# Zeros written by GpSimd, dummy matmuls from the outset, attention tile 0 in fp16 parts, and new instruction orders

### What does this kernel compute?

```python
x = x + attn(layernorm(x))        # q,k,v projections; window softmax; @ Wo + bo
# attention: scores = q . k_win (64 keys); probs = softmax; out = probs . v_win
x = x + ffn(layernorm(x))
# ffn: probs = softmax(x @ router_w.T + router_b); top 6, renormalised -> gate
#      out = sum_e (x @ expert_w[e]) * gate[:, e]
```

### Which lines change?

- GpSimd writes the zeros of wp (in two memsets, with a semaphore of their own) in place of VectorE; ScalarE's first activation waits for the memset of warm only.
- The dummies (F) multiply a tile of ones in fp32r, one matmul of 512 columns each instead of two bf16 ones of 256, and start when VectorE has written the ones; they write the bank that the next step is to use. 12 stand ahead of T 0, one behind it, and two later.
- WHOLE is empty: PV of tile 0 runs in fp16 and bf16 parts as the other tiles do, with the rounding (PH) on ScalarE and the subtraction (PL) on GpSimd.
- The expert loads 4 to 7 are issued only once MT 1 is done.
- All five lists of tags are laid out anew.

```diff
-WHOLE = (0,)
+WHOLE = ()
 SP_ORDER = [
-    ("EL", 0), ("EL", 1), ("EL", 2), ("EL", 3), ("WOL", 0), ("XRL", 0), ("ROWS", 0), ("EL", 4), ...
+    ("EL", 0), ("EL", 1), ("EL", 2), ("EL", 3), ("WOL", 0), ("XRL", 0), ("ROWS", 0), ("HOLD", 2), ("EL", 4), ...
 ACT_ORDER = [
-    ("WQ", 0), ("WQ", 1), ("TC", 0), ("Q", 0), ("E", 0), ("Q", 1), ("TC", 1), ("E", 2), ("E", 6), ("RW", 0), ("VT", 0), ("ST", 0), ("E", 7), ("Q", 2),
+    ("WQ", 0), ("TC", 0), ("RW", 0), ("WQ", 1), ("Q", 0), ("Q", 1), ("VT", 0), ("TC", 1), ("E", 2), ("Q", 2), ("E", 1), ("V2", 0), ("E", 5), ("ST",
+    0), ("E", 6), ("VT", 1), ("TC", 2), ("PH", 0), ("E", 4), ("Q", 3), ("ST", 1), ("E", 0), ("PH", 1), ("V2", 1), ("E", 7), ("VT", 2), ("Q", 4), ("Q",
 DVE_ORDER = [
-    ("LA", 0), ("LV", 0), ("LA", 1), ("LV", 1), ("WK", 0), ("LX", 0), ("LX", 1), ("LA", 3), ("TC", 0), ("LA", 2), ("LA", 4), ("LV", 3), ("LV", 2),
+    ("LA", 0), ("LV", 0), ("LA", 1), ("LV", 1), ("WK", 0), ("LX", 0), ("LX", 1), ("TC", 0), ("WK", 1), ("EX", 0), ("LA", 4), ("K", 0), ("LA", 2),
 PE_ORDER = [
-    ("F", 14), ("T", 0), ("Q", 0), ("K", 0), ("Q", 1), ("S", 0), ("T", 1), ("VT", 0), ("K", 1), ("MT", 0), ("SF", 0), ("K", 2), ("ST", 0), ("K", 3),
-    ("Q", 2), ("S", 1), ("T", 2), ("VT", 1), ("Q", 3), ("S", 2), ("MT", 1), ("PV", 0), ("S", 3), ("K", 4), ("Q", 4), ("SF", 1), ("MT", 2), ("ST", 1),
+    ("F", 0), ("F", 1), ("F", 2), ("F", 3), ("F", 4), ("F", 5), ("F", 6), ("F", 7), ("F", 8), ("F", 9), ("F", 10), ("F", 11), ("T", 0), ("F", 12),
+    ("K", 0), ("Q", 0), ("Q", 1), ("S", 0), ("K", 1), ("T", 1), ("VT", 0), ("MT", 0), ("S", 1), ("Q", 2), ("K", 2), ("SF", 0), ("ST", 0), ("VT", 1),
+    ("K", 3), ("MT", 1), ("T", 2), ("S", 2), ("Q", 3), ("K", 4), ("SF", 1), ("ST", 1), ("MT", 2), ("VT", 2), ("Q", 4), ("S", 3), ("PV", 0), ("Q", 5),
+    ("SF", 2), ("ST", 2), ("K", 5), ("MT", 3), ("PV", 1), ("SF", 3), ("ST", 3), ("Q", 7), ("VT", 3), ("S", 4), ("Q", 6), ("OT", 0), ("MT", 4), ("S",
+    5), ("F", 13), ("WO", 0), ("PV", 2), ("SF", 4), ("ST", 4), ("PV", 3), ("MT", 5), ("S", 6), ("OT", 1), ("X2T", 0), ("WO", 1), ("SF", 5), ("ST", 5),
...
+                if kind == "HOLD":
+                    sp.wait_ge(mt_full, k)
...
+            for g in range(GROUPS):
+                nc.gpsimd.memset(wp[:, g, :, :], 0.0).then_inc(wp_zero, 1)
...
-            act.wait_ge(zeroed, 1)
+            act.wait_ge(warm_up, 1)
...
+            nc.vector.memset(hot[:, :].bitcast(F32), 1.0).then_inc(hot_up, 1)
+            nc.vector.memset(warm[:, :], 0.0).then_inc(warm_up, 1)
             nc.vector.memset(mv1[:, 4, :], 1.0)
-            nc.vector.memset(warm[:, :], 0.0)
...
-            nc.vector.memset(wp[:, :, :, :], 0.0)
...
-            pe.wait_ge(ident_up, 1)
+            pe.wait_ge(hot_up, 1)
...
                 if kind == "F":
-                    unit = ident[:, :].bitcast(BF16)
-                    for h in range(2):
-                        nc.tensor.matmul(e_ps[:, 0, h * 2 * P:(h + 1) * 2 * P], unit[:, 0:P], unit, start=True, stop=True)
+                    ones = hot[:, :].rearrange("p (a n) -> p a n", a=1).broadcast_to([P, 4, P])
+                    nc.tensor.matmul(next_bank(n_step), hot[:, :], ones, start=True, stop=True)
```

More of the change, by code:

```diff
@@ L86 @@
 SP_ORDER = [
-    ("EL", 0), ("EL", 1), ("EL", 2), ("EL", 3), ("WOL", 0), ("XRL", 0), ("ROWS", 0), ("EL", 4), ("EL", 5), ("EL", 6), ("EL", 7), ("Y", 0), ("Y", 1),
-    ("Y", 2), ("Y", 3),
+    ("EL", 0), ("EL", 1), ("EL", 2), ("EL", 3), ("WOL", 0), ("XRL", 0), ("ROWS", 0), ("HOLD", 2), ("EL", 4), ("EL", 5), ("EL", 6), ("EL", 7), ("Y",
+    0), ("Y", 1), ("Y", 2), ("Y", 3),
 ]
 POOL_ORDER = [
[4 rows of a table removed]
[4 rows of a table added]
 ]
 ACT_ORDER = [
[6 rows of a table removed]
[7 rows of a table added]
 ]
 DVE_ORDER = [
[13 rows of a table removed]
[13 rows of a table added]
 ]
 PE_ORDER = [
[10 rows of a table removed]
[10 rows of a table added]
 ]
@@ L190, in build @@
         we_l = sb("we_l", [P, EXPERTS, KC, DIM], F32R)
+        hot = sb("hot", [P, P], F32R)
         ident = sb("ident", [P, P], F32)
@@ L253, in build @@
         e_high, e_low_dve, e_low_pool = sem("e_high"), sem("e_low_dve"), sem("e_low_pool")
-        zeroed = sem("zeroed")
+        zeroed, hot_up, warm_up, wp_zero = sem("zeroed"), sem("hot_up"), sem("warm_up"), sem("wp_zero")
         ones_up, ident_up, masks_up, upper_up = sem("ones_up"), sem("ident_up"), sem("masks_up"), sem("upper_up")
@@ L458, in _ @@
                     act.wait_ge(w_loaded[k], 16)
-                    act.wait_ge(zeroed, 1)
+                    act.wait_ge(wp_zero, 1 + k)
                     nc.scalar.activation(wp[:, k, :, P:GW].rearrange("p c (b n) -> p c b n", n=QB)[:, :, :, ROW_K:ROW_K + HD],
@@ L598, in _ @@
                     dve.wait_ge(w_loaded[k], 16)
-                    dve.wait_ge(zeroed, 1)
+                    dve.wait_ge(wp_zero, 1 + k)
                     own = wp[:, k, :, 0:P].rearrange("p c (b n) -> p c b n", n=QB)
@@ L803, in _, with next_bank @@
             late_before = [[t for t in E_RING if E_RING.index(t) % 2 == n][-1] for n in range(2)]
-            for tag in PE_ORDER:
+            def next_bank(n):
+                tag = next(t for t in PE_ORDER[n:] if t[0] not in ("F", "ST"))
+                if tag in M_RING:
+                    wait_misc(tag)
+                    return misc_bank(tag)
+                if tag in A_RING:
+                    wait_a(tag)
+                    return a_ps[:, 0, :]
+                if tag in E_RING or tag in LATE_RING:
+                    wait_e(tag)
+                    return e_bank(tag)
+                return misc[:, 0, :]
+            for n_step, tag in enumerate(PE_ORDER):
                 kind, k = tag
@@ L813, in _ @@
                 if kind == "F":
-                    unit = ident[:, :].bitcast(BF16)
-                    for h in range(2):
-                        nc.tensor.matmul(e_ps[:, 0, h * 2 * P:(h + 1) * 2 * P], unit[:, 0:P], unit, start=True, stop=True)
+                    ones = hot[:, :].rearrange("p (a n) -> p a n", a=1).broadcast_to([P, 4, P])
+                    nc.tensor.matmul(next_bank(n_step), hot[:, :], ones, start=True, stop=True)
                 if kind == "T":
                     at = 0
+                    pe.wait_ge(ident_up, 1)
                     for n in CHUNK_ROWS[k]:
```

### What did one profiled run look like?

The page is one execution under the profiler, slowest core; times in us unless marked ns, Lnnn a source line. Parts: engine busy times, 40 slices in busy tenths (PEclk is TensorE's granted clock), DMA queues, the critical chain, the costliest instruction groups (busy, mean ns, idle before and its releaser), DMA issues.

```text
span 108.6 us, 2579 instructions; the slowest of 8 cores (104.2 to 108.6 us)
## 1 busy us (share of the span) xinstructions
PE 97.8 (90%) x926; PEld 76.9 (71%) x926; DVE 69.9 (64%) x214; ACT 47.5 (44%) x101; POOL 53.8 (50%) x64
## 2 busy tenths in 40 slices
PE   2994999839999999979999999999999989999970
PEld 1764867629768857648768888888888858888860
DVE  5847876623756604969883899707569857937571
ACT  4040639319087548694037670834340245063300
POOL 4276400304904990779800188598409316916630
PEclk9999999997699679999999999999999999999998
DMA  2999999983000000000000000000000000100003
GB/s 71 156 243 299 302 333 259 273 216 118 0 0 6 0 0 0 6 3 0 6 0 0 6 6 0 0 0 0 0 6 0 0 0 0 48 0 0 0 11 134
DMA packets 3035, 6.80 MB, mean 63 GB/s; under 512 B 336, under 2 KB 1616, under 8 KB 3024
## 3 DMA queue, kind: packets, MB, share of 16 engines
q1 hardware_dynamic: 3024, 6.65, 21.8%
HBM read 6.12 MB, written 0.52 MB: 61 GB/s over the span
## 4 chain that ended last, share of the span: by engine, by line
PE 67%; DMA 10%; DVE 8%; issue 5%; SPq 4%; ACT 4%; DVEq 0%
PE a_ps L937 22%; PE e_ps L937 11%; DMA we_raw<-ew 10%; PE e_ps L843 6%; PE a_ps L882 4%; PE a_ps L860 4%; PE misc L892 3%; PE misc L911 3%; ACT prob L498 3%; DVE acc L732 2%; PE e_ps L832 2%; PE a_ps L874 2%; PE misc L866 2%; SPq L372 1%; DVE gate L579 1%
## 5 line engine op out<-in xcount | busy, mean ns | idle before, releaser
L427 POOL TENSOR_TENSOR we_l<-we_raw,we_h 128x512 fp32r<-128x512 f32 x8 | 10.1, 1268 | 16.6 <-ACT we_h L493 16.6
L937 PE MATMUL a_ps<-we_h,x_h 128*128 128x512 f32 x40 | 16.4, 410 | 0.0
L937 PE MATMUL a_ps<-we_l,x_h 128*128 128x512 f32 x40 | 15.7, 392 | 0.0
L937 PE MATMUL a_ps<-we_h,x_l 128*128 128x512 f32 x40 | 15.6, 391 | 0.0
L434 POOL TENSOR_TENSOR prob_l<-prob,prob_h 128x1024 f16<-128x1024 f32 x6 | 13.1, 2175 | 4.5 <-ACT prob_h L504 4.5
L445 POOL TENSOR_TENSOR acc_p<-acc_p,tmp 128x512 f32<-128x512 f32 x8 | 10.4, 1294 | 8.7 <-ACT tmp L532 8.5
L732 DVE SCALAR_TENSOR_TENSOR acc<-a_ps,gate,acc 128x256 f32<-128x256 f32 x19 | 9.2, 483 | 5.7 <-PE a_ps L937 4.9
L843 PE MATMUL e_ps<-xT,wp 128*128 128x128 f32 (+1 forms) x48 | 10.8, 372 | 1.7 <-DVE xT L624 1.7
L493 ACT ACTIVATE we_h<-we_raw 128x512 fp32r<-128x512 f32 x16 | 9.6, 623 | 5.6 <-DMA we_raw<-ew 5.5
L498 ACT ACTIVATE prob<-a_ps 128x1024 f32<-128x1024 f32 x8 | 8.2, 1023 | 7.6 <-PE a_ps L882 7.5
L843 PEld LDWEIGHTS e_ps<-xT,wp 128*128 128x128 f32 x48 | 8.4, 225 | 3.2 <-issue 1.9
(11 more groups left out here) (138 smaller groups left out, 206.4 us busy)
## 6 DMA issues: line engine op xcount, KB each, us to landing
we_raw<-ew SPq DMA_DIRECT2D x8, 512.0 KB, 12.9
x<-xr_in SPq DMA_DIRECT2D x1, 512.0 KB, 10.4
out<-y SPq DMA_DIRECT2D x4, 128.0 KB, 1.7
xh<-x_in SPq DMA_DIRECT2D x3, 128.0 KB, 3.3
xh<-x_in SPq DMA_DIRECT2D x1, 256.0 KB, 5.2
wo<-wo_in SPq DMA_DIRECT2D x1, 256.0 KB, 11.2
w<-w_in SPq DMA_DIRECT2D x1, 180.0 KB, 4.5
w<-w_in SPq DMA_DIRECT2D x1, 160.0 KB, 4.5
```

The costliest lines, as they stand in the source:

```text
L427: nc.gpsimd.tensor_tensor(we_l[:, k], we_raw[:, k], we_h[:, k].bitcast(F32), ALU.subtract).then_inc(e_low_pool, 1)
L937: last = nc.tensor.matmul(eb, x[:, c, toks], w[:, 2 * g:2 * g + 2, c, :], start=(n == 0), stop=(n == len(parts) - 1))
```

### How fast was the old version?

| what | value |
|---|---|
| time, median of 3 | 111.75 us |
| the profiled execution: its time, its span | 110.87 us, 108.6 us (core 7; the cores 104.2 to 108.6) |
| busy of the span: TensorE, VectorE, ScalarE, GpSimd | 97.8, 69.9, 47.5, 53.8 us |
| chain that ended last | TensorE 67%, DMA 10%, VectorE 8%, issue 5% |
| prob_l by GpSimd (L434), x6 | 2175 ns each |
| wp<- memset by VectorE, 128x1536 | 1.90 to 3.24 us |
| first 16 PV matmuls in fp16 parts (L899, L900) | 42.96 to 43.38 us |
| 30 dummy matmuls (L816) | 2.16 us to 7.13 us |

### What happened to the run time?

Change in run time: -7.5%.

| what | before | after |
|---|---|---|
| time, median of 4 | 111.77 us (111.61 to 111.85) | 103.48 us |
| ratio, 95% interval | | 0.9254 [0.923, 0.9278] |
| span of the slowest core in the profile | 108.6 us | 101.2 us |
| mean granted clock of that core | 0.964 | 1.000 |
| TensorE busy | 97.8 us | 91.7 us |

What follows compares the result with a forecast made beforehand. TensorE, busy almost without a gap from about 24 to 104 us, was taken as the bound, with waits before. 2.5 - 0.7 + 0.5 + 0.7 + 1.0 = 4.0 us, rounded to 3.3 less: 108.4 us, range 105.6 to 111.2.

Steps and rivals of the forecast that it cites:

- The lost clock: TensorE's granted clock of 0.73 and 0.57 in two 4 us stretches; denser work may keep half the loss: 1.0 us.
- The stop of 2.23 us: TensorE standing in the middle of a group of score matmuls while expert loads run; holding loads returns 0.7 us.
- 0.7 us rounded down: Whole kernel: the sum of 4.0 us was lowered to 3.3 us for waits that the new lists bring.
- The fp32 matmuls of tile 0: PV of tile 0, two groups of 1.86 and 1.96 us, 0.42 us in parts: 2.5 us counted as saved.
- the charge: Two more roundings on ScalarE and two GpSimd subtractions of 2.2 us between exponential and PV: 0.7 us against the gain.
- The early copy of xT: At the start, VectorE copies xT before waiting for a late load: 1.0 us, half perhaps eaten by waits, so 0.5.
- the zeros and the dummies change little: Zeros written by GpSimd and the new dummy matmuls: claimed to change little, with no time counted.

### Why the time fell by more than twice the forecast

**The main cause.** The later issue of four expert loads and the new order of the instructions, together, took away a stop of TensorE and a time at half clock. Before, TensorE stopped at about 21 us on seven of eight cores, for 0.7 to 2.6 us, in the middle of a group of score matmuls and with no engine to wait for; and on all eight cores its granted clock fell to the half level (1.2 GHz) for 3.4 or 6.8 us in all, somewhere between 23 and 40 us. On the slowest core these two cost 2.2 us and 3.4 us, 5.6 us of the 7.4 us by which the span shrank. After the change that stop and the low clock are gone on all cores before the experts. What is left is a shorter and later stop, on six cores and up to 2.1 us long (at 27.5 us), without low clock behind it.

The two parts of the change need each other:

| lists | expert loads 4 to 7 | rest of the change | ratio to the kernel before, same chip |
|---|---|---|---|
| old | held to 14.3 us or later | no | 0.978 [0.969, 0.988] |
| new | not held | yes | 0.985 [0.972, 0.998] |
| new | held to 17.4 us or later | no | 0.951 [0.933, 0.970] |
| new | held to 17.0 us or later | yes | 0.947 [0.938, 0.956] |

Not held, these loads are issued from 7.5 to 9.4 us on. Holding them alone, in the kernel before, cut the stop on core 0 from 2.56 to 0.37 us, took it from the other six cores, and left half of the clock loss; the time fell by 2.2% (108.0 us). Taking the hold out of the changed kernel brought a stop of 2.97 us and half clock back on one of the three cores that could be read, a wait of 3.32 us for VectorE and half clock on two of them, and 107.9 to 109.3 us. The new lists and the hold together, with nothing else of the change, took 105.2 us, at full clock on all cores before the experts. The first chip gave the whole change 7.5%.

**Why the stop is a fetch of instructions.** The record shows three things that the work at that place can't explain.

- The place goes by the number of the instruction. Counted in order of time, with waits and weight loads, the matmul that comes late is TensorE's 444th on all seven cores of the kernel before, and the 445th in the changed kernel without the hold, although the new lists have other work there. The later stop after the change is at the 700th on all its six cores, 256 further on.
- The DMA queue q8 brings packets of 16 KB, seven or eight per core in the span. TensorE has 2,008 instructions in the kernel before, 7.8 times 256; no other engine has more than 313.
- The stop ends with the packet. In the 31 stops at these places, in six profiled executions, TensorE goes on 1.3 to 1.6 us after the end of a q8 packet, but for one with 0.9 us (core 7 before). Before, the first packet started at 19.4 to 20.8 us on the seven cores with the stop, and at 18.0 us on core 1, which had none; with the loads held it started at 16.1 to 18.3 us in the kernel before and at 16.4 to 17.6 us in the changed kernel.

TensorE's timeline on core 0 of the kernel before, where the packet lay at 20.71 to 21.63 us:

```profile
23.23 0.24 PE L860 MATMUL a_ps<-kst,q 32*64 32x96 f32 x1 [2.56 <-issue]
```

What the loads do at that time, answers of the DMA view, core 7 before (20 to 22 us), then core 5 after (16 to 18 us); the share is of 16 engines in 2 us:

```profile
q1 hardware_dynamic: 148, 0.54, 100.1%
q8 instruction: 1, 0.02, 6.5%
```

```profile
q1 hardware_dynamic: 214, 0.37, 48.3%
q8 instruction: 1, 0.02, 3.2%
```

The loads fill the DMA engines, 100%, and the packet comes 3.2 us later than where they take 48%. On core 7 it also takes twice as long (6.5% of 32 engine-microseconds is 2.1 us, against 1.0 us); on the other six cores with the stop it took 0.9 to 1.1 us, so the late start is what they have in common. That holding the loads brings the packet forward and shortens or removes the stop is shown; that the packet carries TensorE's instructions is read from the three points and was not tested by itself. The Trainium skill, "Runtime: NRT & Kernel Launch", section "Instruction fetch mechanics", has an engine's instruction memory refilled in blocks of 16 KiB, 256 instructions, and calls the cost of crossing a block mostly hidden: the packet's size agrees (0.02 MB), and so does the distance of 256 instructions between the two stops, but in these traces the cost was up to 3.0 us and not hidden.

**The steps of the forecast.**
- The lost clock, 1.1 and 1.7 us in two stretches, was to come back by half, and 1.0 us was put down for it. This is the step that failed most: the slowest core had lost 3.4 us between 7 and 54 us and got all of it back. The half was a guess with no row behind it, half of 2.8 us would have been 1.4 us, and the two stretches were of one core and left out 0.6 us of the loss; the others had lost 1.7 or 3.4 us each.
- The stop of 2.23 us was counted at 0.7 us returned, since the held loads still run near that time. The mechanism, a stop that the loads cause, was right; the size failed: on the slowest core all of it returned. The fear had something in it, as on six cores a stop of 0.2 to 2.1 us came at 27.5 us, where the loads run now.
- These two terms were put at 1.7 us and measured 5.6 us. That, and 0.7 us rounded down from the forecast's own sum of 4.0 us, is most of what lies between 3.3 and 8.3 us. The spans account for 7.4 us alone: the profiled execution of the kernel before took 110.9 us, its median 111.8 us.
- The fp32 matmuls of tile 0 (probabilities times values) were the surest term, 2.5 us less 0.7 us for the work put on ScalarE and GpSimd. That step failed, the other way: with tile 0 put back to fp32 the changed kernel took 103.99 us, beside 104.26 us for the changed kernel, and its cores spanned 0.9 us more (medians), not 1.8 us. The matmul time was saved as forecast (1.86 us to 0.4 us, twice), but the charge was too small. VectorE's timeline after, core 5, with GpSimd's subtraction beside it:

```profile
28.76 2.59 DVE L645 TENSOR_TENSOR we_l<-we_raw,we_h 128x512 fp32r<-128x512 f32 x1
...
31.68 0.68 DVE L645 TENSOR_TENSOR we_l<-we_raw,we_h 128x512 fp32r<-128x512 f32 x1
```

```profile
28.67 2.13 POOL L440 TENSOR_TENSOR prob_l<-prob,prob_h 128x1024 f16<-128x1024 f32 x1 [0.18 <-ACT prob_h L510]
```

- A subtraction of the same shape takes VectorE 2.59 us where GpSimd's has started first, and 0.68 us where it starts while GpSimd is idle. Behind the slow one TensorE waited 1.39 us for VectorE's maxima at 32 us, and 0.77 us for GpSimd at 23 us: 2.2 us of waits that the fp32 form doesn't have, against about 2.9 us saved. The Trainium skill, "SBUF — State Buffer", section "SBUF: two separate sides", says that a VectorE operation with two SBUF inputs and a GpSimd operation share one pair of ports as an exclusive lock, and that the loser blocks; the trace agrees, as VectorE's subtraction ends 0.54 to 0.55 us after GpSimd's in all 16 cases of that profile where GpSimd's started first. With the expert loads not held, two such slow subtractions came close together on two cores (2.59 and 2.61 us) and TensorE waited 3.32 us.
- The early copy of xT, TensorE's first input, by VectorE was counted at 0.5 us. In the changed kernel the first projections start 1.5 us earlier (medians over the cores, 9.5 and 8.0 us); with the copy alone moved, in the kernel before with the loads held, some 0.3 us was kept at the first scores and nothing behind them, and the time showed nothing. The direction was right, the worth not shown.
- That the zeros and the dummies change little is neither shown nor refuted: with the old zeros and dummies but the new lists and the hold the kernel took 105.2 us at full clock, a ratio within the interval of the whole change's on that chip, but two cores started their projections at 9.4 and 9.5 us and were up to 1.5 us slower than the others. Without the three later dummies the changed kernel took 102.5 us beside 104.3 us, so these bring nothing.

**What stays open.** Why the clock of the old lists falls at 31 us even where there was no stop (core 1 before; five cores with the loads held), and that of the new lists with the loads held doesn't, was narrowed but not settled. It is none of the fp32 matmuls of tile 0, the fp32r dummies or the zeros, as each was put back or left out with the clock staying up. What is left is the order of the lists; which move in them matters, no run shows. On cores at full clock the lists were worth little by themselves: 102.5 and 103.3 us with the old lists and the hold, 101.0 to 102.5 us with the new. Of the 7.4 us of span, some 0.9 us are not accounted for by the stop, the clock and the parts of tile 0. The gain of the change also differs between chips, 7.5% and 5.3%: the kernel before took 111.8 us on one and 110.3 us on the other, the changed one 103.5 and 104.3 us; no run explains that.

### What carries over to other kernels?

When TensorE stops in the middle of a group of like matmuls and the profile names no releaser, count the instructions up to the stop, on all cores and in a second kernel, and look at the instruction queue and at what the DMA queues carry then; spacing loads that nobody needs yet can be worth more than the matmuls saved. Read the granted clock of every core, because the slowest one sets the time, and count what a stop costs together with the half clock behind it. Before moving an elementwise pass to GpSimd, ask which VectorE operations will run beside it.

### What did the runs show of the hardware that was not expected?

- TensorE stopped at an instruction number and not at a piece of work: at its 444th or 445th instruction for up to 3.0 us, or at its 700th for up to 2.1 us, and went on 1.3 to 1.6 us after a 16 KB packet of the instruction queue had ended (0.9 us once).
- The idle time of 0.7 to 2.6 us at 21 us was followed, 1.3 to 3.1 us after its end, by half clock for 3.4 or 6.8 us. With waits of 1 to 2 us after the change (core 0: 2.08 us with no releaser at 27.5 us) the clock stayed at 1.00.
- Half clock came in portions: 1.70 to 1.71 us lost, or two or three times that, on every core and in every kernel where it came before the experts.
- A subtraction on VectorE (128x512) that began behind one on GpSimd (128x1024) took up to 2.59 us and ended 0.54 to 0.55 us after it (16 cases in the profile after the change); one that began while GpSimd was idle took 0.68 us.
